# Sixty independent bf16 matmuls between the last routing product and the first expert step

**Profiler page.** The page is one execution under the profiler, slowest core; times in us unless marked ns, Lnnn a source line. Parts: engine busy times, 40 slices in busy tenths (PEclk is TensorE's granted clock), DMA queues, the critical chain, the costliest instruction groups (busy, mean ns, idle before and its releaser), DMA issues.

```text
span 2158.3 us, 44335 instructions
## 1 busy us (share of the span) xinstructions
PE 2039.2 (94%) x14782; PEld 1711.0 (79%) x14782; DVE 1437.0 (67%) x3307; ACT 1126.2 (52%) x2087; POOL 881.9 (41%) x797
## 2 busy tenths in 40 slices
PE   5899999999999998599999999999999999999997
PEld 4576677777777776389998999988999889998996
DVE  6787888888888887556565665656656566565662
ACT  2465655555566656245455554545545455454552
POOL 3233333334333332234544445544455444454432
PEclk8899999999999999689999999999999999999998
DMA  3457556665655664124343142341424314234131
GB/s 109 123 125 136 130 123 133 128 130 134 130 132 132 123 134 122 72 86 142 91 145 84 26 145 35 91 144 29 145 34 149 86 27 142 30 88 139 26 85 20
DMA packets 144730, 221.57 MB, mean 103 GB/s; under 512 B 28455, under 2 KB 124332, under 8 KB 141392
## 3 DMA queue, kind: packets, MB, share of 16 engines
q1 hardware_dynamic: 106752, 110.23, 22.9%
q0 software_dynamic: 37840, 109.54, 18.5%
HBM read 223.69 MB, written 59.94 MB: 131 GB/s over the span
## 4 chain that ended last, share of the span: by engine, by line
PE 83%; DVE 5%; issue 3%; ACT 3%; DMA 2%; SPq 2%; POOL 0%; DVEq 0%; POOLq 0%; ACTq 0%
PE bank L1565 14%; PE bank L1566 14%; PE bank L1567 14%; PE bank L1789 6%; PE bank L1791 6%; PE bank L1790 6%; PE bank L1572 6%; PE bank L1633 5%; PE bank L1604 3%; PE bank L1621 3%; DMA kst<-parts_rows 2%; DVE mx L1103 2%; PE bank L1751 1%; PE bank L1560 1%; PE bank L1670 1%
## 5 line engine op out<-in xcount | busy, mean ns | idle before, releaser
L1565 PE MATMUL bank<-xeT_hi,w_lo 128*128 128x512 f32 (+2 forms) x1440 | 501.6, 348 | 5.4 <-issue 4.2
L1368 DVE TENSOR_TENSOR hid<-sg,bank 128x512 f32<-128x512 f32 (+2 forms) x360 | 199.5, 554 | 460.2 <-PE bank L1567 420.6
L1566 PE MATMUL bank<-xeT_lo,w_hi 128*128 128x512 f32 (+2 forms) x1440 | 505.0, 351 | 0.0
L1567 PE MATMUL bank<-xeT_hi,w_hi 128*128 128x512 f32 (+2 forms) x1440 | 504.3, 350 | 0.0
L914 ACT ACTIVATE sg<-bank 128x512 f32<-128x512 f32 (+2 forms) x360 | 177.1, 492 | 548.8 <-PE bank L1567 547.7
L842 ACT ACTIVATE probs<-bank 128x512 f32<-128x512 f32 x512 | 297.6, 605 | 219.4 <-PE bank L1621 219.3
L1103 DVE TENSOR_REDUCE mx<-bank 128x2 f32<-128x512 f32 x512 | 343.4, 688 | 67.2 <-PE bank L1604 51.7
L1349 DVE TENSOR_TENSOR w_lo<-w_raw,w_hi 128x1536 fp32r<-128x1536 f32 x180 | 315.4, 1753 | 20.5 <-ACT w_hi L896 20.3
L1789 PE MATMUL bank<-w_hi,hid_lo 128*128 128x256 f32 x1080 | 312.7, 290 | 0.7
L755 POOL DMA_INDIRECT out_x<-ye,tab x135 | 223.0, 1652 | 217.0 <-DVE ye L1386 184.4
L1567 PEld LDWEIGHTS bank<-xeT_hi,w_hi 128*128 128x128 f32 x1440 | 277.2, 193 | 37.1
(11 more groups left out here) (205 smaller groups left out, 3301.1 us busy)
## 6 DMA issues: line engine op xcount, KB each, us to landing
kst<-parts_rows SPq DMA_DIRECT2D x384, 64.0 KB, 2.5
parts_rows<-qparts SPq DMA_DIRECT2D x32, 384.0 KB, 3.0
parts_rows<-kparts SPq DMA_DIRECT2D x32, 384.0 KB, 2.7
qst<-parts_rows SPq DMA_DIRECT2D x64, 192.0 KB, 3.0
x_tok<-in_x SPq DMA_DIRECT2D x32, 256.0 KB, 5.0
out_x<-x_tok SPq DMA_DIRECT2D x32, 256.0 KB
qst<-parts_rows SPq DMA_DIRECT2D x64, 128.0 KB, 3.1
y_rows<-y_tok SPq DMA_DIRECT2D x32, 256.0 KB, 2.2
```

Source lines behind the costliest of these rows:

```text
L1565: pe.matmul(dst, st_lo, mv_hi, start=start, stop=False)
L1566: pe.matmul(dst, st_hi, mv_lo, start=False, stop=False)
L1567: return pe.matmul(dst, st_hi, mv_hi, start=False, stop=stop)
```

**Old kernel.**

| what | value |
|---|---|
| median of 3 runs | 2161.13 us (2159.67 to 2161.7) |
| profiled execution | 2160.04 us, span 2158.3 us, mean granted clock 0.974 |
| busy over the span | PE 94%, VectorE 67%, ScalarE 52%, GpSimd 41% |
| last routing product | starts at 890.14 us |
| first expert product | starts at 908.19 us |

**Computes.**

```python
# cond: normalise x * s1, then q, k, v with weights scaled by the styles
attn = softmax(einsum('bhqd,bhkd->bhqk', q, k) * scale)
out  = einsum('bhqk,bhkd->bhqd', attn, v)  # heads put back together
out  = einsum('bsh,oh->bso', out, w_weight) * w_dc + einsum('bsh,oh->bso', v_flat, u_weight) * u_dc
# ffn: top 2 of 8 experts per token, at most cap tokens per expert
logits = clip(xf @ Wr, -CLAMP, CLAMP)
top_v, top_i = top_k(logits, 2)
xe = zeros((E, cap + 1, D)).at[experts, pos_safe].set(xf[tokens])[:, :cap]
h  = silu(einsum('ecd,edf->ecf', xe, W1)) * einsum('ecd,edf->ecf', xe, W3)
ye = einsum('ecf,efd->ecd', h, W2)
out = zeros((T, D)).at[tokens].add(wk[:, None] * ye[experts, minimum(pos_safe, cap - 1)])
```

**Modification.**

`last()` now issues sixty bf16 matmuls first, with one 128x128 block of `kst[1]` as weights and 512 columns of `kst[1]` as data. Each writes bank 2 from scratch, and nothing reads what they write; the first expert step later starts its own sums in that bank. No wait is added or removed.

```diff
+IDLE_TURNS = 60
...
+            def idle_turns():
+
+                for n in range(IDLE_TURNS):
+                    pe.matmul(sc_ps[0][:, 0:2 * S], kst[1][:, 0, 0:P], kst[1][:, 0:2, :].rearrange("p h s -> p (h s)"),
+                              start=True, stop=True)
+
             def last():
+                idle_turns()
                 for b in (0, 1):
                     pe.wait_ge(drained[b], BANK_TOTAL[b])
                 turn(Count(0), 0)
```

**Predicted.** It took a chain without TensorE (routing entries out, slot table back, tokens gathered) as the bound. Products cost nothing; the gain was at most 6.4 us, likelier none, or 2 to 3 if the clock fell partway: 2160.5 us, range 2153.5 to 2162.5.

**After the run.** Change in run time: +0.32%.

With the sixty products the kernel takes 2168.07 us (median of 8 runs, 2166.13 to 2169.55), before 2161.26 us (median of 8, 2156.88 to 2162.78). The ratio is 1.0032, 95% interval 1.0021 to 1.0043: slower, by about 7 us. The profiled executions lie 9.5 us apart in their spans, 2167.8 and 2158.3 us, more than the medians, since the one of the kernel after is the slowest of its eight; they can be compared piece by piece.

The account below looks back on a forecast made before the run.

Parts of the forecast that it names:

- the sixty products fit into the wait for the first step's tokens: TensorE's idle wait before the first expert step: products started at 890.3 take about 14.3 us, ending near 904.6, before tokens at 906.4.
- the clock rises in them and falls again, so that the first expert step gains nothing: First expert step: full clock after some 3 us of products, then likely lower again, nothing won; chance of same time 0.56.
- the idle time around two short transposes: Between last added product and first expert product: about 1.8 us idle, two transposes, 1.15 us idle, likely letting the clock fall.
- The sign that the prediction leaned on: Ahead of the second expert step: 1.92 us idle before 936.37 was enough for clock 0.50 to follow at 938.
- the sixty products cost nothing since they end before the tokens: TensorE's wait for the first step's tokens: products end near 904.6, tokens come at 906.4, so they should cost nothing.
- the kernel could be slower only if the sixty products never left the lower clock: Wait for tokens: products at 0.43 us each take 26 us, ending 10 us late, 2171 us; chance of slower 0.07.
- The most that could be won, 6.4 us if the clock held through the step: Second step's transposes come at 925.5, limited by GpSimd's gathers, instead of 931.9: 2154.7 us; chance of faster 0.37.

**Why the prediction was wrong.**

**The measured outcome.** The kernel became slower by 0.32% (2168.07 against 2161.26 us) because 120 more instructions ahead of the expert loop moved the loop's first instruction to just ahead of the end of one of the 16.4 KB pieces in which the program is fetched. After each of the loop's two jumps back TensorE then ran three products and stood still for 2.51 and 2.16 us more, and ran on at the lower clock: 554.03 us in place of 543.67 for the stretch that holds both jumps. At the first jump the fetch of the next piece began 0.36 us after the first product behind the jump, and the stop ended 2.69 us after that. Sixty products with almost no work in them lost no less (2174.25 us against 2165.24 us, ratio 1.0043, 1.0026 to 1.0059); twelve small products more behind the sixty full ones took the loss away (2166.36 us, ratio 0.9999, 0.9986 to 1.0012); with 56 full products in place of sixty the stop came after seven products in place of three, and with 30 it did not come.

**That the sixty products fit into the wait for the first step's tokens: right.** The forecast was 14.3 us, to 904.6; they took 14.82, to 905.47, and the tokens came at 907.19.

**That the clock rises in them and falls again, so that the first expert step gains nothing: right.** The clock was 1.00 from 895 us and 0.50 from 910 to 915, and the second step's transposes moved by +0.57 us. The reason given, the idle time around two short transposes (1.72 and 1.15 us), fits the sixty: the step's first products already stand 0.21 us apart, the pace of the lower clock, so the clock fell before them. It is not the whole reason: with 72 products the 1.72 us were gone, and the clock still fell about 2 us into the step. Whether the 1.15 us or the step's own small products let it fall there was not told apart. The sign that the prediction leaned on, that 1.92 us idle ahead of the second step's first product were enough for 0.50 to follow, did not hold: in the kernel after the same stop was 1.91 us, and the clock stayed at 1.00 (936 to 940 us).

**That the sixty products cost nothing since they end before the tokens: the step that failed.** The sum held only what happens in the wait. That the products also lengthen the program in front of a loop was not a term of it, and that term was 10.36 us in the profiled execution, 4.92 in stops and 5.44 at the lower clock. A row that pointed to it stood in the page of the kernel before: 5.4 us idle ahead of the expert products, 4.2 us of it put down to "issue", where the engine waits for nothing that the profile shows; 2.3 us of that are the stops at the two jumps.

**That the kernel could be slower only if the sixty products never left the lower clock: wrong for the same reason.** 2171 us was named for it, and the measured time is near that by chance: the products ran at the upper clock from 895 us on, for 10 of their 14.8 us, and ended before the tokens.

**The most that could be won, 6.4 us if the clock held through the step:** not seen in any profiled execution, so it stays open.

**What to carry to other kernels.**

Instructions that cost no time where they stand can cost time elsewhere: they move every loop behind them, and the first products after a jump back stand still if the loop begins close to the end of a fetched piece. When a change that only adds, drops or unrolls instructions ahead of a loop moves the time by some microseconds, look at the first products after each jump for a second idle time released by "issue", and try a few instructions more or fewer before judging the change itself. To keep the clock up across a wait, look at what is left idle up to the steady work: filling the wait up to the tokens was not enough here, with 1.15 us idle left behind the transposes.

**What the runs showed of the hardware that was not expected.**

- The cost of a jump depends on where its target lies: 1.1 to 1.5 us with one stop, 3.6 us with two (1.11 + 2.51, 1.46 + 2.16), and eight instructions fewer ahead of the loop moved the second stop by four products.
- Behind a single stop at a jump the clock fell in some executions and not in others. After stops of 1.13 to 1.23 us (the kernel before, and sixty full products with twelve small ones) it stayed at 1.00, and the stretch with both jumps took 543.67 and 543.77 us; after 1.29 to 1.47 us (72 and 30 products) it fell, and the stretch took 547.01 and 547.25 us. The length alone does not decide, since 1.91 us idle at the second step of the kernel after brought no fall. That may be part of why executions of one kernel scatter by several microseconds.
- With TensorE busy for 14.82 us the clock rose to 1.00; by the end of 1.72 us idle, 0.41 us of transposes and 1.15 us idle it was down at 0.50, and it stayed there through the 23 us of back-to-back small products that followed (908.75 to 932.47 us).
